# Embedding, windowed attention and mixture of experts on one core: first stage written out, bias split moved, index copies dropped

## The diff under test

The hardware loop over the groups is replaced by written-out code for all 8 groups on every engine. The loads of the biases and of the selector move from behind the weight loads to directly behind the index load, and VectorE does `split_bias` before the statistics of group 0 instead of after its normalisation. The gathers take their column of indices from the loaded table `idx_all`; the copy into `idx_col`, its semaphore, and GpSimd's separate wait before the copy are gone. `held` waits for the given semaphores and then steps a counter.

```diff
--- before.py
+++ after.py
@@ -120,7 +120,6 @@
 
 
             idx_all = sb("idx_all", [P, TILES], I32)
-            idx_col = sb("idx_col", [P, 2, GROUP], I32)
             h_t = sb("h_t", [P, 2, GROUP, D], F32)
             pe_xs = sb("pe_xs", [P, 2, GROUP, D], F32)
             x16 = sb("x16", [P, GROUP, 2, D], F16)
@@ -148,7 +147,6 @@
             s_const = sem("constants_made")
             s_zero = sem("zeros_made")
             s_pad = sem("padding_stored")
-            s_idx = sem("index_column_copied")
             s_emb = [[sem(f"embedding_gathered{r}{u}") for u in range(GROUP)] for r in two]
             s_pe = [[sem(f"position_loaded{r}{u}") for u in range(GROUP)] for r in two]
             s_h = sem("h_added")
@@ -172,13 +170,8 @@
 
             def group_turns(eng, step):
 
-                for r in two:
-                    step(0, r)
-                with eng.Fori(1, GROUPS // 2 - 1) as i:
-                    for r in two:
-                        step(i, r)
-                for r in two:
-                    step(GROUPS // 2 - 1, r)
+                for g in range(GROUPS):
+                    step(g // 2, g % 2)
 
             def after(i, r):
 
@@ -254,13 +247,13 @@
                         load_weights(g + 1, (2, 3))
 
                 sp.dma_start(idx_all[:], x_idx).then_inc(s_idx_in, 16)
+                sp.dma_start(sel[:], part_sel).then_inc(s_bias_in, 16)
+                sp.dma_start(brow[:], biases).then_inc(s_bias_in, 16)
                 load_positions(0, 0)
                 for c in range(DC):
                     sp.dma_start(w_in[:, c, 0:3 * D], wqkv[c * P:(c + 1) * P, :]).then_inc(s_w_in[c], 16)
                 sp.dma_start(own_weights[2][1], wout.rearrange("(c p) n -> p c n", p=P)).then_inc(s_w_in[2], 16)
                 sp.dma_start(own_weights[3][1], wg.rearrange("(c p) n -> p c n", p=P)).then_inc(s_w_in[3], 16)
-                sp.dma_start(sel[:], part_sel).then_inc(s_bias_in, 16)
-                sp.dma_start(brow[:], biases).then_inc(s_bias_in, 16)
                 load_positions(0, 1)
                 for dst, src in ((iota_e[:], iota8), (base[:, 0, :], region_base), (b1_col[:], b1),
                                  (token_no[:], token_of), (slot_no[:], slot_iota.to_broadcast([P, SLOTS])),
@@ -284,11 +277,8 @@
 
                 def gather(i, r, u):
                     t = (i * 2 + r) * GROUP + u
-                    wait(pool, s_emb[r][u], i * 16)
-                    g_.tensor_copy(idx_col[:, r, u:u + 1], idx_all[:, bass.ds(t, 1)]).then_inc(s_idx, 1)
-
-                    held(pool, s_passed, (s_idx, t + 1), (s_h_out[r][u], i * 16), (s_xs, t + 1 - 2 * GROUP))
-                    g_.indirect_dma_start(h_t[:, r, u, :], None, emb, bass.IndirectOffsetOnAxis(idx_col[:, r, u:u + 1], 0))\
+                    held(pool, s_passed, (s_h_out[r][u], i * 16), (s_xs, t + 1 - 2 * GROUP))
+                    g_.indirect_dma_start(h_t[:, r, u, :], None, emb, bass.IndirectOffsetOnAxis(idx_all[:, t:t + 1], 0))\
                       .then_inc(s_emb[r][u], 16)
 
                 def inv_std(i, r, u):
@@ -433,15 +423,15 @@
                         low_part(*expert_row(g, w))
 
                 v_.memset(v_t[:, :, :, DH:VW], 1.0 / XS).then_inc(s_ones, 1)
+                dve.wait_ge(s_bias_in, 2 * 16)
+                split_bias(dve, v_, brow[:], bs3[:], all_bias3[:], PS, sel, s_bias_step, s_bias)
+                dve.wait_ge(s_bias, 1)
+                v_.tensor_copy(bias3[:], all_bias3[:, OB_OUT:OB_2]).then_inc(s_bias, 1)
                 statistics(0, 0)
                 for w, src, dst in own_weights:
                     dve.wait_ge(s_w_hi, w + 1)
                     low_part(src, dst)
                 normalise(0, 0)
-                dve.wait_ge(s_bias_in, 2 * 16)
-                split_bias(dve, v_, brow[:], bs3[:], all_bias3[:], PS, sel, s_bias_step, s_bias)
-                dve.wait_ge(s_bias, 1)
-                v_.tensor_copy(bias3[:], all_bias3[:, OB_OUT:OB_2]).then_inc(s_bias, 1)
                 group_turns(dve, step)
 
             @block.tensor
```

## The program it belongs to

```python
emb = emb_table[x]                       # table of 50257 x 256
h = emb + pe[None, :, :]                 # sine and cosine position table
n = _layernorm(h, axis=-1)
qkv = (n @ Wqkv + bqkv).reshape(B, S, 3, H, Dh)
# attention over a window of 128 on each side, 16 heads of 16
h = h + attention(qkv) @ Wout + bout
# 8 experts, the best 2 of each token, hidden size 1024
h = h + ffn(_layernorm(h, axis=-1))
```

## The kernel as it stood

| | |
|---|---|
| time, median of 3 runs | 1115.45 us (1114.34 to 1117.16) |
| time of the profiled execution | 1117.06 us |
| span of the profiled execution | 1115.3 us |
| TensorE busy / weight loads | 928.2 us (83%) / 678.5 us (61%) |
| VectorE busy | 705.7 us (63%) |
| ScalarE busy | 542.3 us (49%) |
| GpSimd busy | 603.2 us (54%) |
| mean granted clock of TensorE | 0.925 |
| moved by DMA | 97.04 MB, mean 87 GB/s |

### One profiled run, no edit

One profiled execution on the slowest core, in us unless ns is written; L12 is line 12 of the kernel. 1 busy time (PEld: TensorE's weight loads), 2 busy tenths in 40 slices (PEclk: granted clock), 3 DMA queues, 4 the chain that ended last, 5 costly groups with the idle time before them and its releaser, 6 DMA issues. The chain is left out here.

```text
span 1115.3 us, 30573 instructions
## 1 busy us (share of the span) xinstructions
PE 928.2 (83%) x9792; PEld 678.5 (61%) x9793; DVE 705.7 (63%) x2190; ACT 542.3 (49%) x1031; POOL 603.2 (54%) x675
## 2 busy tenths in 40 slices
PE   0777692699998889998998308999999999999995
PEld 0333241155655555565555207989989898989984
DVE  6767684788888788888885213544545454545542
ACT  2455472067777766777777304333434343433431
POOL 6442421045566756676667532656666565656553
PEclk9968776599999999999999658999999999999998
DMA  7587875122224333333311012323232222323222
GB/s 236 156 274 265 288 244 166 54 69 74 74 73 76 75 86 74 76 75 76 74 41 41 29 48 32 50 49 53 47 52 42 52 44 50 47 47 52 45 45 29
DMA packets 110868, 97.04 MB, mean 87 GB/s; under 512 B 24666, under 2 KB 104666, under 8 KB 110621
## 3 DMA queue, kind: packets, MB, share of 16 engines
q1 hardware_dynamic: 92014, 70.50, 22.6%
q0 software_dynamic: 18752, 25.25, 12.7%
HBM read 59.33 MB, written 36.51 MB: 86 GB/s over the span
## 5 line engine op out<-in xcount | busy, mean ns | idle before, releaser
L935 DVE CUSTOM_DVE_ANT_0 junk<-psum,masks 128x384 bf16<-128x384 f32 (+1 forms) x512 | 260.5, 537 | 63.7 <-PE psum L1097 45.3
L897 ACT ACTIVATE probs<-psum 128x768 f32<-128x768 f32 (+1 forms) x256 | 200.8, 785 | 128.7 <-PE psum L1115 125.4
L1379 ACT ACTIVATE gel<-psum,b_col 128x256 f32<-128x256 f32 x312 | 131.0, 471 | 255.9 <-PE psum L1516 255.9
L1355 POOL DMA_INDIRECT out<-y,dst_row x78 | 158.2, 2028 | 158.8 <-DVE y L1466 140.2
L1516 PE MATMUL psum<-xT_e,w 128*128 128x256 f16 x1872 | 213.7, 275 | 2.8 <-ACT xT_e L1370 2.8
L1531 PE MATMUL psum<-w,h 128*128 x1872 | 210.6, 273 | 0.0
L1097 PE MATMUL psum<-ks,qz 112*128 112x384 f16 (+2 forms) x576 | 171.0, 316 | 43.1 <-DMA ks<-valid_row 24.0
L1516 PEld LDWEIGHTS psum<-xT_e,w 128*128 x1872 | 184.5, 99 | 25.8 <-issue 3.2
L1531 PEld LDWEIGHTS psum<-w,h 128*128 128x128 f16 x1872 | 181.6, 98 | 20.4
L825 POOL TENSOR_SCALAR_AFFINE_SELECT probs<-probs 128x512 f32<-128x512 f32 x120 | 77.0, 642 | 125.9 <-ACT probs L897 125.2
L1347 POOL DMA_INDIRECT xin<-x_rows,src_row x78 | 103.7, 1329 | 39.4 <-issue 23.5
(11 more groups left out here) (148 smaller groups left out, 1102.1 us busy)
## 6 DMA issues: line engine op xcount, KB each, us to landing
w_in<-w SPq DMA_DIRECT2D x32, 512.0 KB, 5.4
v_rows<-v_t SPq DMA_DIRECT2D x8, 544.0 KB, 4.3
vs<-v_rows SPq DMA_DIRECT2D x16, 272.0 KB, 4.5
pe_xs<-pe_tab SPq DMA_DIRECT2D x32, 128.0 KB, 5.0
h_rows<-h_t SPq DMA_DIRECT2D x32, 128.0 KB, 4.2
q_stack<-qk SPq DMA_DIRECT2D x32, 128.0 KB, 2.2
k_stack<-qk SPq DMA_DIRECT2D x32, 128.0 KB, 2.2
ks<-k_stack SPq DMA_DIRECT2D x32, 128.0 KB, 2.8
```

Source lines behind the costliest of these rows:

```text
L897: a_.activation(probs[:, p % 4, 0:n, :, :].rearrange("p j a t -> p (j a t)"), flat_pt(p)[:, 0:n * TWO], ACT.Exp, scale=SCALE).then_inc(s_e ...
L935: v_.tensor_tensor_reduce(out=junk[:, s % 2, 0:width], in0=psum[:, s % 2, 0:width], in1=masks[:, at:at + width], scale=1.0, scalar=-3.0e38 ...
L1355: nc.gpsimd.indirect_dma_start(k.out, bass.IndirectOffsetOnAxis(dst_row[:, u, h:h + 1], 0), y[:, u, h, :], None, compute_op=ALU.add).then_ ...
L1379: nc.scalar.activation(gel[:, u % 2, f, :], psum[:, bank, at:at + SLOT], ACT.Gelu_apprx_tanh, bias=k.b1_col[:, bass.ds(e * FC + f, 1)], sc ...
```

## Forecast, written ahead of the run

It took VectorE, waiting on GpSimd's gather rounds, to set the first stage's turns. From 1115.4 us, gains of 17 and 5.5 us (22.5 us) less 2 us for transfers gave 1095 us, range 1088 to 1104.

## Timing with the edit

| | before | after |
|---|---|---|
| median time | 1115.28 us (1114.34 to 1117.16) | 1094.32 us (1093.65 to 1095.29) |
| profiled execution, its span | 1117.06 us, 1115.3 us | 1093.84 us, 1092.1 us |
| first statistics of group 1, the second | 29.15 us | 23.87 us |
| first instruction of VectorE in the second stage | 180.65 us | 157.90 us |
| from there to the end of the span | 934.7 us | 934.2 us |

The account below looks back on a forecast made before the run.

Parts of the forecast that it names:

- The step on the gathers: First stage, GpSimd: dropping the index copy and the wait behind it saves 2.8 us a group, 17 us over groups 1 to 6.
- The term of the bias split: Kernel start: moving the 8.8 us split ahead delays the first statistics by about 3 us; net gain 5.5 us.
- The step that said the loop brings nothing: Loops: they show no idle time at their turns, so writing them out brings nothing by itself.
- The deduction of 2 us for transfers: First stage: 17 us turns ask for more than 300 GB/s, TensorE has little slack; 2 us off the gain.
- The way to end slower: First stage: code fetched over busy transfer engines stalls TensorE, strided index columns slow the gathers; 1121 us, slower 0.02.

## Afterwards

### Why the prediction was right, and where its terms were off

**The outcome.** 1094.3 us was measured where 1095 was forecast, 21.0 us below the kernel before (ratio 0.9814). The main cause is that a gather on GpSimd no longer waits for a copy of its index column: with the loop written out and the biases early, putting the copy and its wait back alone made the kernel 1111.65 us and started the second stage 19.1 us later. The first stage as a whole is 22.75 us shorter in the traces and the rest of the kernel unchanged. Made one after the other in this order, the parts move the start of the second stage by 2.5 us (loop written out), 16.1 us (gathers) and 4.2 us (early bias split). The shares depend on the order: with the copies still in, the early bias split brought 1.1 us, and the gathers then the 19.1 us.

**The step on the gathers held.** It read GpSimd's round of copy (0.18 us), wait (0.85 us), gather (1.02 us) and power (0.59 us) as what ends VectorE's wait, and took 2.8 us off each of six turns, 17 us. Measured: rounds of 1.78 to 1.91 us instead of 2.66, VectorE's wait for GpSimd 1.2 us a turn instead of 3.8 us, and from the written-out kernel with the copies to the one without them, both with the late bias split, 16.1 us. In the turns of groups 2 to 6 the gain was 2.3 to 2.5 us (19.4-19.6 us became 17.1-17.2 us), less than the 2.8 us forecast: 0.17 to 0.19 us stayed ahead of a gather and not 0.1 us. Group 1's turn gained 3.7 us (20.87 to 17.20 us), which the forecast did not foresee and which brought the sum near 17 us again. That the wait was the greater cost was shown by making each copy one gather ahead: the gap between copy and gather fell from 0.85 to 0.17 us, the turns from about 19.5 to 17.4 us. Taking the copies out as well gave 16.9 to 17.1 us.

**The term of the bias split was too large.** It was forecast as 8.8 us off the chain less about 3 us for later first statistics, 5.5 us net (by its own terms 5.8 us). With the bias loads and the split put back to their old places alone, the second stage started at 162.06 us and not at 157.90, so the term is 4.2 us; in the times it is 1.3 us by the ratios, within their intervals. The first statistics do start 2.8 us later (12.01 against 9.24 us), as forecast, and those of the second group 4.9 us earlier, but the turn behind them is 18.9 us instead of 17.2. The net counted only VectorE's time on that path. VectorE waits there 4.0 us for gathers (1.40, 1.74 and 0.84 us). Issuing these gathers earlier took the wait away and brought nothing (second stage at 158.06 us against 157.90): in that trace TensorE, whose projections of the first group start only at 25 us, holds up ScalarE and through it VectorE, for 2.08 us where later turns have 0.5 to 0.7 us.

**The step that said the loop brings nothing was wrong by 2.5 us.** It looked for idle time at the loop's turns and found none. The cost lay inside: in a looped turn three tiles' statistics took 4.29 us on VectorE, in written-out code 3.98 us with the same instructions, all of it between the addition and the instruction behind it (0.56 against 0.45 us from start to start), and whole turns took 20.0-20.2 us instead of 19.4-19.6. The loop written out alone made the kernel 1113.55 us from 1115.79 (ratio 0.9976, 0.9966 to 0.9985). The Trainium skill (Runtime: NRT & Kernel Launch, "Instruction fetch mechanics") says that a taken branch whose target lies outside the two pages of instructions at hand stalls the engine until they are fetched, and that this is one reason why kernels prefer to be unrolled. The direction agrees; what the traces show, however, is small gaps within the body and not a stall at a jump. Whether these are from fetching or from addresses and wait values held in registers was not tried.

**The deduction of 2 us for transfers was wrong.** The forecast took 2 us off for busy transfer engines and for a TensorE with only 2 to 6 us of slack a turn. Turns of 17 us do ask for more than 300 GB/s and got them: 323 GB/s at 0.99 busy and 302 GB/s at 0.94. With 7 of 8 experts' weight loads left out the transfer engines were at 0.60 busy, the turns still 17.1 us, and the second stage started only 0.2 us earlier, so almost nothing was lost there. TensorE's slack before was 5.9 and 7.0 us in the two turns whose rows the forecast names and 2.4 us in the turn between them (17.82 us busy of 20.21). After, it is 0.2 us in every other turn and 4.8 us in the turns between, and the turns are 16.9 and 17.1 us long. A high share of busy transfer engines was read as a limit without a wait that ended in a transfer.

**The total was closer than its terms, by luck.** 20.5 us were forecast for the first stage. Plus 2.5 for the loop, plus 2 that were not lost to transfers, less 0.9 at the gathers and 1.3 at the biases, this is the 22.8 us of the traces: two misses to one side and two to the other. The medians differ by 21.0 us and the profiled executions by 23.2, because that of the kernel before, at 1117.06 us, lay 1.8 us above its median and that of the kernel after 0.5 us below its own. In which stage the other executions differ from the profiled ones is not known.

**The way to end slower did not show.** It was priced at 1121 us without a sum. Code of five engines without a loop brought no stall to TensorE, all of whose waits in the first stage end with VectorE or ScalarE, and a column of the loaded table is gathered as fast as the copied one: 0.99 us at the median against 1.02 us with the copies made ahead.

### What to carry to other kernels

When one engine issues gathers and also serves another engine with small results, look at the gap ahead of each gather: a one-column copy of 0.18 us cost 1.03 us a round, 0.85 us of it because the gather waited for the copy's semaphore; make the operand ready a round ahead, or read it where it already lies. Transfer engines at 0.99 busy need not be a limit: here they held nothing up; see whether an engine's wait ends in a transfer, and test it by leaving loads out. Before pricing work moved off a chain at the start, ask which engine is next on it. Where a kernel has both looped and written-out turns, take the loop's price from their difference in the trace.

### What the runs showed of the hardware

A gather takes GpSimd longer beside some VectorE instructions. The first four gathers took 1.64, 2.03, 1.69 and 0.97 us in the kernel after, where the bias split on 3 partitions runs beside them, and 1.14, 0.98, 0.95 and 0.95 us with the split put back to its old place. The Trainium skill (SBUF — State Buffer, "SBUF: two separate sides") explains it by a pair of ports that VectorE and GpSimd take by turns, for a whole instruction, when VectorE works in a two-port mode or, against a GpSimd instruction that reads the on-chip memory, has two inputs there. The index copies agree with it. With the copies put back and the split early, a copy that started beside a VectorE instruction of two inputs took 1.19 us instead of 0.18 to 0.20, and ended just behind it (8.61 and 8.55 us):

```profile
7.27 1.28 DVE L561 SCALAR_TENSOR_TENSOR all_bias<-bs,sel,all_bias 3x1032 bf16<-3x1032 bf16 x1
7.42 1.19 POOL L283 COPY idx_col<-idx_all 128x1 int32<-128x1 int32 x1
```

A second such copy there took 1.21 us, and one in the kernel before 1.22 us, each ending within 0.1 us of the VectorE instruction. A gather need not wait so long: the one at 9.67 us in the kernel after took 0.97 us, beside the end of a subtraction of two inputs and a conversion. Which part of a gather is held up is not isolated by any run.

TensorE's granted clock went up and down with the turns: 0.68 on the mean in the turn from 42.78 us and 0.92 in the next. In the kernel after it was granted 0.50 (1.2 GHz) from 51.35 to 60.00 us, behind a pause of 4.79 us, and 1.00 (2.4 GHz) from 63.0 to 80.0 us, after it had worked since 51.35 us without a pause. Sixteen transposes took 1.87 us at the lower level and 1.31 us at the higher. In the turns with the slow transposes VectorE waited 0.71 us for ScalarE's scaled weights, in the others 0.50 us, so the clock can account for no more than the 0.2 us between turns of 17.08 and 16.86 us.
